# Group 0's x1 by tiles, its turned states unjoined into the out product, halves for its high and low parts, and a new order of loads and steps

**Profile.** The page is one execution under the profiler, slowest core; times in us unless marked ns, Lnnn a source line. Parts: engine busy times, 40 slices in busy tenths (PEclk is TensorE's granted clock), DMA queues, the critical chain, the costliest instruction groups (busy, mean ns, idle before and its releaser), DMA issues.

```text
span 149.7 us, 3045 instructions; the slowest of 8 cores (148.4 to 149.7 us)
## 1 busy us (share of the span) xinstructions
PE 139.6 (93%) x1077; PEld 131.0 (87%) x1077; DVE 106.1 (71%) x349; ACT 97.3 (65%) x206; POOL 98.6 (66%) x101
## 2 busy tenths in 40 slices
PE   7976998899999899999999999999999999999950
PEld 5866787688789699998999999999999999999950
DVE  3988975867999999999956507758757402948563
ACT  4195386643768593697599877696865369946820
POOL 5302968195048859998999998495756536955181
PEclk9999599999999999999999999999999999999997
DMA  3999970296000690000000000000000000200032
GB/s 13 326 290 315 314 267 10 70 245 250 2 0 0 201 346 20 2 0 4 0 0 0 4 0 0 0 4 0 2 2 4 0 0 0 73 1 0 0 114 96
DMA packets 3856, 11.15 MB, mean 74 GB/s; under 512 B 641, under 2 KB 1410, under 8 KB 3074
## 3 DMA queue, kind: packets, MB, share of 16 engines
q1 hardware_dynamic: 3698, 10.83, 23.1%
q10 hardware_dynamic: 144, 0.13, 0.3%
HBM read 9.91 MB, written 1.05 MB: 73 GB/s over the span
## 4 chain that ended last, share of the span: by engine, by line
PE 71%; DVE 21%; issue 2%; DMA 1%; POOL 1%; ACT 1%; DVEq 0%
PE ps_acc L539 9%; PE ps_acc L540 9%; PE ps_acc L541 9%; PE ps_hid L540 9%; PE ps_hid L539 9%; PE ps_hid L541 9%; PE ps_gate L606 3%; PE ps_T L571 3%; PE ps_hid L660 2%; PE ps_out L623 2%; DVE wup_raw L1289 2%; DVE scanned L1173 2%; PE ps_beta L593 1%; DVE turned_in L1156 1%; DMA cols_sb<-cols 1%
## 5 line engine op out<-in xcount | busy, mean ns | idle before, releaser
L512 POOL TENSOR_TENSOR hid_lo<-past,hid_hi 128x512 fp32r<-128x512 f32 x30 | 41.0, 1370 | 22.0 <-ACT hid_hi L770 21.5
L939 ACT ACTIVATE past<-ps_hid,cols_sb 128x256 f32<-128x256 f32 x62 | 25.8, 468 | 18.2 <-PE ps_hid L541 13.0
L770 ACT ACTIVATE hid_hi<-past 128x512 fp32r<-128x512 f32 x31 | 19.6, 633 | 1.0
L539 PE MATMUL ps_hid<-x1T_hi,wup_hi 128*128 128x256 f32 x64 | 18.7, 292 | 0.0
L539 PE MATMUL ps_acc<-wdown_hi,hid_hi 128*128 128x256 f32 x64 | 18.6, 291 | 0.0
L540 PE MATMUL ps_hid<-x1T_lo,wup_hi 128*128 128x256 f32 x64 | 18.1, 282 | 0.0
L541 PE MATMUL ps_hid<-x1T_hi,wup_lo 128*128 128x256 f32 x64 | 18.0, 282 | 0.0
L540 PE MATMUL ps_acc<-wdown_lo,hid_hi 128*128 128x256 f32 x64 | 18.0, 281 | 0.0
L541 PE MATMUL ps_acc<-wdown_hi,hid_lo 128*128 128x256 f32 x64 | 17.9, 280 | 0.0
L540 PE MATMUL ps_hid<-yT_lo,fup_hi 128*128 128x256 f32 x62 | 17.5, 283 | 0.0
L539 PE MATMUL ps_hid<-yT_hi,fup_hi 128*128 128x256 f32 x62 | 17.5, 282 | 0.0
(11 more groups left out here) (229 smaller groups left out, 395.3 us busy)
## 6 DMA issues: line engine op xcount, KB each, us to landing
scales<-s SPq DMA_DIRECT2D x2, 1024.0 KB, 10.2
x_in<-x_own SPq DMA_DIRECT2D x4, 256.0 KB, 6.4
past<-x_past SPq DMA_DIRECT2D x2, 512.0 KB, 6.4
wup_raw<-w SPq DMA_DIRECT2D x1, 1024.0 KB, 9.3
wdown_raw<-w SPq DMA_DIRECT2D x1, 1024.0 KB, 12.2
wup_raw<-q SPq DMA_DIRECT2D x1, 1024.0 KB, 8.5
wdown_raw<-q SPq DMA_DIRECT2D x1, 1024.0 KB, 7.7
out<-rows_g SPq DMA_DIRECT2D x3, 256.0 KB, 2.5
```

The source lines that it names most:

```text
L512: nc.gpsimd.tensor_tensor(low, plain, high.bitcast(F32), ALU.subtract).then_inc(low_done, 1)
L539: nc.tensor.matmul(dst, w_hi, a_hi, start=start, stop=False, **kw)
L770: return nc.scalar.activation(dst, src, ACT.Identity, scale=scale, bias=bias)
L939: last = nc.scalar.activation(plain[:, h, :], hidden(q, h), ACT.Silu, bias=bias[:, m:m + 1])
```

**Starting point.**

| | before |
|---|---|
| median of 3 runs | 151.66 us (150.79 to 167.97) |
| profiled execution, its own time | 151.5 us |
| its span, slowest core (all: 148.4 to 149.7) | 149.7 us |
| PE / DVE / ACT / POOL busy | 139.6 / 106.1 / 97.3 / 98.6 us |
| granted TensorE clock, 8 to 12, 12 to 16, 16 to 20, 20 to 24 us | 1.00, 0.85, 0.73, 1.00 |
| PE busy of 20 us, from 40, 60, 80, 100, 120 us | 19.52, 20.00, 20.00, 20.00, 20.00 us |

**Task.**

```python
xn = layernorm(x) ; then the attention block on xn:
    h    = layernorm(xn, n1_g, n1_b)
    beta = h @ in_proj_w.T                      # 64 real and 64 imaginary parts
    c[t] = a * exp(i*frequency) * c[t-1] + beta[t]      # a = sigmoid(log_decay), over the sequence
    eig  = coupling applied to c                # real and imaginary
    x1   = xn + sigmoid(h @ gate_w.T + gate_b) * (eig @ out_proj_w.T)
    x2   = x1 + silu(layernorm(x1, n2_g, n2_b) @ mlp_w1.T + mlp_b1) @ mlp_w2.T + mlp_b2
x = x + layernorm(x2)
y = layernorm(x)                                # then a feed-forward block with dequantised weights
z = y + 0.5 * (silu(layernorm(y) @ w1 + b) @ w2 + b)
x = x + layernorm(z)
```

**Change tried.** Group 0 alone: the two products of `turn_back` are no longer joined; the out product takes both, the second with a new weight `wout_back`, the negated `wout` with its halves of rows exchanged. x1 with its statistics, factor and norm is made by tiles, and each tile's transposes wait for its norm alone. The copy to the high part and the subtraction for the low part go by halves, and up:0 waits for the second half only where it uses it. The loads are in a new order, and so are the steps of all engines; the products of zeros stand at other steps and in other numbers.

```diff
-        wout = sb("wout_sb", [P, D])
+        wout, wout_back = sb("wout_sb", [P, D]), sb("wout_back", [P, D])
...
+        LOADS = in_order("""
+            cols:0 const:0 gate_row:0 x:0 past:0 x:1 win:0 past:1 coup:0 gate_rows:0 x:2 wgate:0 w1:0
+            gain_rows:0 win_rows:0 x:3 wout:0 w2:0 later_rows:0""")
         TENSOR = in_order("""
-            warm_in_gate:31 turn_x:0 turn_spiral:0 beta_bias:0 turn_spiral:1 gate_product:0 beta:0 past_sum:0
-            turn_spiral:2 past_sum:1 turn_spiral:3 spiral_total:0 past_sum:2 past_sum:3 state_of_offset:0
-            state:0 couple:0 turn_x:1 out:0 beta:1 turn_x1:0 gate_product:1 turn_x:2 up:0 beta:2 up:1 out:1
-            turn_x:3 up:2 down:0 up:3 gate_product:2 turn_x1:1 beta:3 down:1 out:2 down:2 up:4 down:3 up:5 up:6
...
+            turn_x:0 turn_spiral:0 beta_bias:0 beta:0 turn_spiral:1 gate_product:0 past_sum:0 turn_spiral:2
+            past_sum:1 turn_spiral:3 turn_x:1 spiral_total:0 past_sum:2 past_sum:3 beta:1 state_of_offset:0
+            state:0 couple:0 gate_product:1 turn_x:2 out:0 beta:2 out:1 turn_x1:0 gate_product:2 up:0 turn_x:3
+            up:1 up:2 down:0 gate_product:3 beta:3 down:1 out:2 turn_x1:1 up:3 down:2 up:4 up:5 up:6 down:3
+            down:4 turn_x1:2 out:3 up:7 down:5 up:8 up:9 down:6 up:10 down:7 down:8 turn_y:0 up:11 down:9
...
         VECTOR = in_order("""
-            split_frequency:0 angles:0 angles:1 powers:0 cosine:0 spiral:0 x_variance:0 norm_first:0
-            turn_by_chunk:0 past_stats:0 past_variance:0 past_stats:1 turn_by_chunk:1 past_variance:1
-            x_variance:1 offsets:0 x_variance:2 x_mean:1 rotate_in:0 offset_share:0 x_variance:3 past_dots:0
-            x_mean:2 x_ratio:0 scan:0 turn_back:0 join_turned:0 first_residual:0 x1_variance:0 x1_mean:0
-            x_ratio:1 x_mean:3 rotate_in:1 scan:1 low_x1:0 turn_back:1 dequantise:0 dequantise:1 join_turned:1
-            rotate_in:2 first_residual:1 x1_variance:1 scan:2 x1_mean:1 x_ratio:2 turn_back:2 join_turned:2
...
+            split_frequency:0 angles:0 angles:1 x_variance:0 powers:0 cosine:0 norm_first:0 spiral:0
+            x_variance:1 turn_by_chunk:0 turn_by_chunk:1 past_variance:0 past_stats:0 past_stats:1 x_mean:1
+            past_variance:1 x_variance:2 rotate_in:0 offsets:0 x_mean:2 x_variance:3 x_ratio:0 x_ratio:2
+            offset_share:0 past_dots:0 rotate_in:1 scan:0 x_mean:3 turn_back:0 scan:1 turn_back:1 first_tile:0
+            first_tile:1 join_turned:1 first_shift:0 first_shift:1 x_ratio:1 rotate_in:2 low_x1:0 dequantise:0
+            first_residual:1 x1_variance:1 scan:2 dequantise:1 turn_back:2 join_turned:2 x1_mean:1 x_ratio:3
+            rotate_in:3 first_residual:2 low_x1:1 scan:3 x1_variance:2 turn_back:3 join_turned:3 x1_mean:2
...
-        IDLE = {("turn_x1", 0): 41, ("turn_x", 0): 38, ("gate_product", 0): 4, ("turn_x", 1): 14, ("turn_x",
-                2): 1}
+        IDLE = {("out", 0): 4, ("turn_x", 0): 30, ("beta", 0): 1, ("out", 1): 13, ("turn_x1", 1): 1,
+                ("turn_x", 2): 5, ("beta", 2): 7}
...
+            for name, n in LOADS:
+                todo[name](n)
...
+            def first_factor(t):
+
+                st = st_1[0]
+                pool.wait_ge(first_var, t + 1)
+                nc.gpsimd.tensor_tensor(st.r[:, t:t + 1], st.var[:, 0, t:t + 1], minus_half[:, 0:1],
+                                        ALU.pow).then_inc(first_factored, 1)
...
+            def first_turn(_):
+
+                n = TURN["turn_x1", 0]
+                if n >= 2:
+                    pe.wait_ge(T_read, n - 1)
+                keep_busy("turn_x1", 0, ps_T[:, 0, :])
+                for t in range(ST):
+                    pe.wait_ge(x2n_done if t == ST - 1 else first_made, 1)
+                    for k in range(KT):
+                        last = nc.tensor.transpose(ps_T[:, k, t * P:(t + 1) * P], x2n[:, 0, t, k * P:(k + 1) * P],
+                                                   ident)
+                last.then_inc(T_ps, 1)
+
             def turn_x1(g):
+                if g == 0:
+                    first_turn(g)
+                    return
...
+                parts = [(0, wout), (1, wout_back)][:2 if g == 0 else 1]
                 for t in range(ST):
-                    last = nc.tensor.matmul(ps_out[:, t, :], back[:, b, 0, t * P:(t + 1) * P], wout[:, :],
-                                            start=(t == 0), stop=True, skip_group_check=True)
+                    for k, weight in parts:
+                        last = nc.tensor.matmul(ps_out[:, t, :], back[:, b, k, t * P:(t + 1) * P], weight[:, :],
+                                                start=(t == 0 and k == 0), stop=(k == len(parts) - 1),
+                                                skip_group_check=True)
                 last.then_inc(out_ps, 1)
...
-                if s == 0:
+                if q == 0:
+                    pe.wait_ge(first_lod, 1)
+                elif s == 0:
                     pe.wait_ge(T_lod, LOW[turn, g])
                 if q == Q - 1:
...
+                        if q == 0 and h == 0 and c == KT - 1:
+                            pe.wait_ge(T_lod, LOW[turn, g])
...
+            def first_norm(t):
+                st = st_1[0]
+                act.wait_ge(first_shifted, t + 1)
+                scaled(x2n[:, 0, t, :], rows_g[:, 0, t, :], st.r[:, t:t + 1],
+                       st.shift[:, t:t + 1]).then_inc(x2n_done if t == ST - 1 else first_made, 1)
...
+                if (turn, g) == ("turn_x1", 0):
+                    for k in range(KT):
+                        scaled(hi[:, 0, k, :], plain_T[:, k, :]).then_inc(T_hid if k == KT - 1 else first_hid, 1)
+                    return
...
             def copy_wout(_):
                 act.wait_ge(coupled_ps, 1)
+                for to, of in HALVES:
+                    scaled(wout_back[of, :], ps_coupled[to, :], -0.5)
                 scaled(wout[:, :], ps_coupled, 0.5).then_inc(wout_made, 1)
...
             def low_T(turn, g, hi, lo):
+                if (turn, g) == ("turn_x1", 0):
+                    for k in range(KT):
+                        if k == KT - 1:
+                            dve.wait_ge(T_hid, LOW[turn, g])
+                        else:
+                            dve.wait_ge(first_hid, 1)
+                        nc.vector.tensor_tensor(lo[:, 0, k, :], plain_T[:, k, :], hi[:, 0, k, :].bitcast(F32),
+                                                ALU.subtract).then_inc(T_lod if k == KT - 1 else first_lod, 1)
+                    return
...
                 nc.vector.tensor_tensor(back[:, b, 0, :], scanned[:, b, :], cos_t[:, 0:W], ALU.mult)
+                if g == 0:
+                    nc.vector.tensor_tensor(back[:, b, 1, :], scanned[:, b, :], sin_t[:, 0:W], ALU.mult).then_inc(turned, 1)
+                    return
...
+            def first_tile(t):
+
+                st, to = st_1[0], slice(t, t + 1)
+                if t == 0:
+                    dve.wait_ge(gate_done, 1)
+                    dve.wait_ge(out_ps, 1)
+                link(nc.vector.scalar_tensor_tensor(out=ps_out[:, t, :], in0=gate[:, 0, t, :], scalar=1.0,
+                                                    in1=ps_out[:, t, :], op0=ALU.add, op1=ALU.mult))
+                last = nc.vector.scalar_tensor_tensor(
+                    out=rows_g[:, 0, t, :], in0=rows_g[:, 0, t, :], scalar=st_x[0].ratio[:, to],
+                    in1=ps_out[:, t, :], op0=ALU.mult, op1=ALU.add)
+                if t == ST - 1:
+                    last.then_inc(gated, 1)
+                    dve.wait_ge(gated, 1)
+                else:
+                    link(last)
+                link(nc.vector.bn_stats(st.raw[:, t, :], rows_g[:, 0, t, :]))
+                link(nc.vector.bn_aggr(st.mv[:, t, :], st.raw[:, t, :]))
+                nc.vector.tensor_scalar(st.var[:, 0, to], st.mv[:, t, 1:2], EPS, None, ALU.add).then_inc(first_var, 1)
+
+            def first_shift(t):
+                st, to = st_1[0], slice(t, t + 1)
+                dve.wait_ge(first_factored, t + 1)
+                nc.vector.tensor_scalar(st.shift[:, to], st.mv[:, t, 0:1], st.r[:, to], -1.0, ALU.mult,
+                                        ALU.mult).then_inc(first_shifted, 1)
```

More of the change, by code:

```diff
@@ L245, in build @@
         gate_rest_made, first_normed = sem("gate_rest_made"), sem("first_normed")
+        first_var, first_factored, first_shifted, first_made, first_hid, first_lod = (
+            sem(n) for n in ("first_var", "first_factored", "first_shifted", "first_made", "first_hid", "first_lod"))
         scanned_made, back_made = sem("scanned_made"), sem("back_made")
@@ L285, in build @@
-            state:0 couple:0 turn_x:1 out:0 beta:1 turn_x1:0 gate_product:1 turn_x:2 up:0 beta:2 up:1 out:1
-            turn_x:3 up:2 down:0 up:3 gate_product:2 turn_x1:1 beta:3 down:1 out:2 down:2 up:4 down:3 up:5 up:6
-            up:7 down:4 gate_product:3 turn_x1:2 down:5 down:6 down:7 up:8 up:9 out:3 up:10 turn_y:0 up:11
```

(85 more changed lines are left out.)

**Effect.** New time over old: 1.0089, so slower.

The changed kernel took 152.94 us (median of 20 runs, 152.29 to 154.09), the kernel before 151.74 us beside it: ratio 1.0089, 95% interval 1.0069 to 1.011. It is slower by 0.9%, where 149.4 us was forecast.

The account below looks back on a forecast made before the run. TensorE is nearly gapless from up:0 at 39.80 us until about 144 us, so up:0's start and the TensorE work behind it set the end. Sum: -3.8 - 1.0 + 2.0 + 0.6 = -2.2 us, 151.66 to 149.4 us, range 146.8 to 152.2.

Parts of the forecast that it names:

- beta:2, out:1 and gate_product:2 leave the full stretch: On TensorE, these three products move ahead of up:0 into its waits, taking 3.8 us off the path.
- tiles and halves: At the end of group 0's chain, halves start up:0 earlier and tiles overlap each other's work, together saving 1.0 us.
- the unjoined states: In group 0, no time saved: VectorE does about 0.85 us less, but the out product doubles from 0.86 us.
- group 1's steps ahead of the first tile: On VectorE, rotate_in:1, scan:1 and turn_back:1 now come earlier; part hides behind waits, charged 2.0 us.
- the start costs 0.6 us: First transposes 1 to 2 us sooner, but turn_x:1 and beta:1 precede the state and 39 fewer idle products run; charged 0.6 us.
- a lower early clock: TensorE at 1.2 GHz for most of 9 to 20 us, state 5 us later, ending at 155 us; under one in ten.

**Why the prediction was wrong.**

The main cause of the measured outcome is the new order of the loads, to which the prediction gave no term at all. With only the loads of win_rows and gain_rows moved ahead of SyncE's wait for the gate's row, the same kernel took 0.996 of the time before (0.9922 to 0.9999); with wgate, x:2 and x:3 ahead of it too, 0.991 (0.9874 to 0.9942); as changed it takes 1.009 (1.0069 to 1.011). So against an order with every needed load early the new order costs about 1.8 points, 2.7 us of 152, and all else in the change together gains 0.9. The forecast missed by 3.5 us (2.2 us faster forecast, 1.3 slower measured); the other 0.8 us or so are terms that were put too large. How the kernel before's own order of loads would do under the new steps was not measured. The prediction went through the lists of steps and never asked when each load is issued and which step waits for it.

How it costs: win_rows is issued at 11.9 instead of 4.4 us. GpSimd's weighting of those rows waits up to 2.3 us for them, and its low parts of wup, behind it in its list, run until 27.7 to 28.2 us on the four cores of the slow kind, and until 26.7 on the fastest core. On the four, a factor queued behind these low parts comes late, and VectorE, which needs it for group 3's mean ahead of group 0's turn_back, goes on at 29.1 instead of 27.9 us. VectorE's scan meets the last low part and takes 1.45 instead of 0.75 us, but this falls into the time that it would else spend waiting for the factor. Then turn_back of group 1 takes 1.95 instead of 0.85 us beside the first low part of wdown. Together that is the 2.4 us by which the first residual is later.

The scan and the half of turn_back that was hit have both their inputs in on-chip memory, and GpSimd reads it at the same time. The Trainium skill's "SBUF — State Buffer", section "SBUF: two separate sides", states that VectorE with two such inputs and a reading GpSimd operation share a port pair as an exclusive lock, and that the later one waits for the whole instruction. The trace agrees in kind: GpSimd's part ends at 33.25 us, and the half of turn_back that began at 32.01 took 1.52 us instead of 0.42 and ended at 33.53, 0.28 us behind the part. The scan ended 0.55 us behind the low part that it met. Both remainders are shorter than the operations are alone (0.42 and 0.75 us), so the trace doesn't show that all of the later one waits.

Then TensorE, empty for 2.8 us, falls to 1.2 GHz: 13 products of zeros and the out product of group 1 took 2.37 and 1.91 us, instead of 1.59 and 1.03 on a core that kept 2.4 GHz. Moving those zeros ahead, so that they fill a part of the gap, brought the changed kernel from 1.009 to 1.002; with the rows early the same edit brought nothing that can be told (0.995 against 0.996). So this loss hangs on the first.

Point by point:

- That beta:2, out:1 and gate_product:2 leave the full stretch and save 3.8 us: right in kind, too large. The stretch from up:0 to the last product became 2.35 us shorter (104.65 to 102.3), the same on nearly every core and in every run with the new step order but one. About 1.0 us of the difference is new empty time of TensorE between 44 and 80 us, most of it while VectorE was late for group 1's and 2's steps (waits of 0.8 us ahead of out:2 and 0.6 us for the next group's low part); the other 0.4 to 0.5 us stay open.
- That tiles and halves save 1.0 us: too large. On cores that kept 2.4 GHz it took 7.9 us from the first residual to up:0, where it took 8.6, so they save 0.7 us: 0.45 of it behind the first x1 transposes (3.34 to 2.89 us), where the halves are, and the rest ahead of them. The norm itself ends hardly sooner, because VectorE, not the wait for a factor, is what a tile takes: with the new parts of group 0 alone, in the old orders, it ended 5.14 instead of 5.20 us behind the first residual's start, and that kernel took 1.002 (0.9987 to 1.0055).
- That the unjoined states gain nothing: borne out. With the new parts alone the first residual starts 4.05 us behind the scan on all eight cores, 3.90 before.
- That group 1's steps ahead of the first tile cost 2.0 us: about right for an undisturbed core. From the state to the first residual it took 6.0 us on the fastest core and, with all needed loads early, on all eight, where it took 4.2: 1.8 us more. On the slow cores it took 8.2, 4.0 more, and the 2.3 us between the two are the late rows'. Putting the steps behind again, with group 1's products on TensorE, gave 1.039, since VectorE was then late for the next groups.
- That the start costs 0.6 us: it didn't. In the two profiles the state came at 25.9 us in the mean of the eight cores, 26.1 before; two cores gained 1.3 and 1.4 us, and two lost 0.6 and 1.3.
- That the time could end at 155 us by a lower early clock, as half the warming products are gone: all eight cores of the changed kernel's profile kept 2.4 GHz from 8 to 20 us (granted clock 1.00). With 31 of the products back the kernel took 1.013 (1.0071 to 1.0193), not less.

The step that failed is the sum's silence on the loads, a term put at nothing without a reason, where the runs show 2.7 us; next is the stretch behind up:0, put at 3.8 us and worth 2.35; and the sum was made for one core. It used the slowest core of one profile as if all eight were it, while the change made steps depend on landings that differ by a microsecond or two from core to core, and the metric takes the worst of eight. The slowest core lay 0.9 to 1.2 us above the mean before and 2.1 us after.

**What to carry to other kernels.**

When a diff reorders loads, list for each load the new issue time, what is queued or waited for ahead of it, and the first step that needs it; a wait on the issuing engine delays all loads behind it, whatever they are for. On several cores, look at all of them: here a step that waited for a load started at eight different times, and the slowest core counted. Splitting work into tiles shortens a chain only if the engine that does the pieces isn't itself the chain.

**What the runs showed that was not expected.**

- Two cores of one execution, with the same program, differ by 4.0 us in their spans (146.9 and 151.0 us) behind a start that was 1.4 us later in one GpSimd step: 1.3 us came through the wait for a factor, 1.1 us through a collision with GpSimd, and 1.6 us through TensorE's lower clock.
- TensorE's clock between 12 and 20 us was 0.50 to 0.70 on some cores and 1.00 on others of the same execution, worth 2 to 3 us in the state's arrival (28.5 against 25.8 to 26.2 us with all needed loads early), with 61 products of zeros ahead of it as with 30. This is left open.
